# A selective-scan block: eight states scaled by ScalarE, B and C taken from the delta-rank product, a second PSUM bank for the input products

## The chip, the core and the metric

One Trainium2 chip, one core of it. TensorE (PE) multiplies and transposes, VectorE (DVE), ScalarE (ACT) and GpSimd (POOL) work on what it leaves, SyncE (SP) and POOL issue DMAs. The metric is the time of one execution on the device in microseconds (us).

## What is computed

Sixteen sequences of 512 positions and 256 channels go through a state-space (Mamba) block with a layer norm before and after it and a residual, and then through a mixture of low-rank experts. Only the first half is touched here. Cut to that:

```python
xz = layernorm(x) @ W_in.T
xc, z = split(xz)                          # 512 channels each
xc = silu(conv4(xc) + conv_b)              # causal, per channel, 4 taps
dBC = xc @ W_x.T                           # 64 delta-rank + 16 B + 16 C
delta = softplus(dBC[..., :64] @ W_dt.T + b_dt)
deltaA = exp(delta[..., None] * A)         # A = -exp(A_log), 16 states
BX = delta[..., None] * Bm[:, :, None, :] * xc[..., None]
hs = scan(h = deltaA * h + BX)             # along the sequence, per channel and state
y = einsum('bldn,bln->bld', hs, Cm) + Dp * xc
x = x + layernorm((y * silu(z)) @ W_out.T)
```

The mean that the first layer norm takes off can be taken off x, or off the columns of `W_in`: the product is the same.

## The kernel before

A **tile** is one sequence. Its 16 states times 4 chunks of 128 channels are 64 **steps**; step t is state t // 4, chunk t % 4. The loop over the 64 steps is the spine of every engine's program, and each engine executes its program in the order in which it is written:

- POOL makes `v` (u times B, position-major) for a whole state at once, four instructions, one state ahead (two buffers).
- PE turns a chunk of `v` to channel-major in PSUM (`bx_ps`, 4 transposes), and turns the scan's result `h` of five steps ago back to position-major (`ht_ps`, 4 transposes, two banks in turn). The `ht_ps` flip of a step waits until the flip two before it has been consumed.
- ACT makes `da` (deltaA) four steps ahead, and for the states in `SHARED` (7 of 16 before) it scales the flipped `h` by C into `part`.
- DVE runs the scan of the step, 128x512, and for the other states it adds the flipped `h`, scaled by C, to `y_acc`.
- POOL adds each `part` of a state to `part_sum` by an accumulating DMA of 1 MB; `SUM_AT` says in which state's turn each of these DMAs is issued. The first two shared states need one between them.

Around this spine lies, in **pieces** hung on the steps (q is a step's number), the preparation of the next tile (`prep`) and the end of the one before (`tail`). The numbers in the tables `X_IN`, `Z_IN`, `OUT`, `DT_IN`, `DT`, `BC_IN`, `U_FLIP` and so on are the steps at which a piece stands. In the order of a tile: flips of the normed x (`XN_FLIP`, q 1 and 2); flips of the finished sums (`ACC_FLIP`, 6 to 9); `X_IN`, the products that make the conv's input, one chunk of 128 channels at q 10, 13, 16 and 20 with its second half a step later; ACT then writes three scaled copies (`tap`) and the fourth (`xc`) out of PSUM, and POOL adds the copies, shifted (`CONV`, three instructions a chunk, q 16 to 28). At q = 28 ACT waits for all twelve of these and takes SiLU of `xc` and of the gate, with a table load on either side. Then PE multiplies by `W_x` (`DT_IN`, `BC_IN`) and `W_dt` (`DT`), ACT takes the softplus (`SOFTPLUS`, q 37, 40, 43, 46: four activations a chunk), POOL makes delta and u (`DELTA`), PE flips u (`U_FLIP`), and `Z_IN` makes the gate's input. POOL norms the x of two tiles ahead at q 53, 55, 57 and 62 (`NORM`).

All products of the pieces go to the two banks of `side`. Before, `X_IN` uses bank 0 alone, so chunk c's product waits until ACT has copied chunk c - 1 out. B and C come from 16 products with `xc` as the stationary operand (`BC_IN`, four each at q 37, 39, 40, 42). The mean of the layer norm is off the columns of `w_in` (centred once at the start by four DVE subtractions, after PE has multiplied by a matrix of 1/256, which waits for the first tile's whole preparation); `NORM` therefore only multiplies by 1/std.

After the 16 tiles the expert phase runs; it is not touched.

## Time and profile before

| | us |
|---|---|
| median of 3 runs | 3082.77 |
| lowest and highest | 3081.71, 3086.36 |
| the profiled execution | 3089.21 |
| its span (first to last instruction) | 3087.2 |
| period of a tile in the middle of the trace | 108.1 |

| busy, share of the span | PE | DVE | ACT | POOL |
|---|---|---|---|---|
| whole execution | 94% | 84% | 66% | 61% |

The period is read from the same instruction in two tiles that follow each other: ACT's SiLU of `xc` starts at 97.6 us in the first tile and at 1612.5 in the fifteenth, 14 periods of 108.2. Setup lasts to about 56 us, the sixteen tiles to about 1800, the expert phase takes the rest. A busy share over the whole execution mixes these; what counts for the change is the tile, and within it which engine waits at which step. Times in a timeline are the start and the length of an instruction, and in brackets how long the engine was idle before it and what released it. Instructions of one engine overlap a little, so lengths add up to slightly more than the distance of the starts.

### The profile page before, as it was taken

How to read it: one execution, taken by the hardware profiler on the slowest of the kernel's cores; microseconds unless marked ns; L12 is line 12 of the kernel's file. 1: busy time of each engine (PE TensorE's matmuls, PEld its weight loads, DVE VectorE, ACT ScalarE, POOL GpSimd, SP SyncE). 2: the span in 40 equal slices, each digit the busy share in tenths (PEclk: the TensorE clock that was granted, in tenths of full speed). 3: DMA queues.
4: the chain of work that ended last, by engine and by line, in shares of the span. 5: the costliest groups of instructions: out<-in, count | busy, mean ns of one | idle time of the engine just before them, and what ended most of it. 6: DMA issues, size and time to landing. Idle time of an engine off the chain costs nothing.

```text
span 3087.2 us, 51879 instructions
## 1 busy us (share of the span) xinstructions
PE 2890.9 (94%) x17232; PEld 2308.7 (75%) x17232; DVE 2598.2 (84%) x3652; ACT 2025.1 (66%) x3298; POOL 1893.3 (61%) x2050
## 2 busy tenths in 40 slices
PE   8899999999999899999999789999999999999997
PEld 5677777777777777777777678888888888888886
DVE  6999999999999999999999977777777777777765
ACT  5887888888788788878888544444444444444443
POOL 2778787777878777787877444444444444444444
PEclk9999999999999999999999999999999999999999
DMA  1323432432343243334324230000000000000000
GB/s 46 69 56 76 89 69 62 90 68 64 76 90 67 64 90 62 69 76 85 68 61 100 62 98 15 21 21 21 21 21 21 21 21 21 21 21 21 15 14 21
DMA packets 67156, 160.35 MB, mean 52 GB/s; under 512 B 4113, under 2 KB 53521, under 8 KB 54225
## 3 DMA queue, kind: packets, MB, share of 16 engines
q0 software_dynamic: 13680, 99.62, 16.3%
q1 hardware_dynamic: 53216, 57.41, 5.7%
q8 instruction: 146, 2.39, 0.3%
q14 instruction: 114, 0.93, 0.1%
HBM read 40.62 MB, written 16.78 MB: 19 GB/s over the span
## 4 chain that ended last, share of the span: by engine, by line
PE 65%; DVE 17%; issue 10%; ACT 5%; POOL 1%; DVEq 0%; DMA 0%; ACTq 0%; POOLq 0%
PE bx_ps L1766 19%; PE side L807 11%; PE ht_ps L812 9%; PE bx_ps L812 8%; DVE h L714 6%; PE ht_ps L1766 5%; PE side L1770 5%; DVE y_acc L700 5%; PE bx_ps L1770 4%; PE side L895 2%; ACT da L531 2%; ACT tap L450 1%; DVE f_rw L1605 1%; DVE f_a_parts L1724 1%; DVE f_a L1718 1%
## 5 line engine op out<-in xcount | busy, mean ns | idle before, releaser
L714 DVE TENSOR_TENSOR_SCAN h<-da,bx_ps 128x512 f32<-128x512 f32 x1024 | 1220.4, 1209 | 87.8 <-PE bx_ps L812 44.0
L382 POOL TENSOR_SCALAR v<-u_t,bc 128x512 f32<-128x512 f32 x1024 | 715.0, 792 | 154.3 <-PE bx_ps L812 101.9
L1376 POOL TENSOR_TENSOR f_aw<-f_a,f_rw_all 128x512 f32<-128x512 f32 x256 | 336.3, 1314 | 670.3 <-DVE f_a L1718 389.0
L812 PE MATMUL ht_ps<-ident,h 128*128 128x128 f32 x4096 | 630.4, 277 | 93.8 <-DVE y_acc L700 69.2
L531 ACT ACTIVATE da<-delta,a_neg 128x512 f32<-128x512 f32 x1024 | 700.6, 720 | 5.2 <-DVE h L714 5.1
L812 PEld LDWEIGHTS bx_ps<-ident,v 128*128 128x128 f32 x4096 | 488.8, 142 | 246.7 <-issue 157.2
L812 PE MATMUL bx_ps<-ident,v 128*128 128x128 f32 x4096 | 626.0, 276 | 18.9 <-POOL v L382 18.7
L812 PEld LDWEIGHTS ht_ps<-ident,h 128*128 128x128 f32 x4096 | 465.7, 142 | 146.0 <-DVE h L714 92.7
L1724 DVE TENSOR_TENSOR f_a_parts<-f_a,f_a_parts 128x512 fp32r<-128x512 f32 x256 | 246.1, 962 | 221.1 <-ACT f_a_parts L1494 221.0
L700 DVE SCALAR_TENSOR_TENSOR y_acc<-ht_ps,bc,y_acc 128x512 f32<-128x512 f32 x512 | 372.5, 728 | 1.6 <-PE ht_ps L812 1.5
L549 ACT ACTIVATE part<-ht_ps,bc 128x512 f32<-128x512 f32 x384 | 262.8, 684 | 123.6 <-PE ht_ps L812 118.9
L1494 ACT ACTIVATE f_a_parts<-f_a 128x512 fp32r<-128x512 f32 x256 | 162.0, 633 | 262.6 <-DVE f_a L1718 137.4
L807 PE MATMUL side<-xn_t,w_in 128*128 128x512 f32 x480 | 250.0, 602 | 35.6 <-ACT xc_zs L452 31.2
L1488 ACT ACTIVATE f_silu<-bx_ps 128x512 f32<-128x512 f32 x256 | 153.6, 600 | 178.9 <-PE bx_ps L1766 99.1
L322 POOL TENSOR_TENSOR xc_zs<-xc_zs,tap 128x511 f32<-128x511 f32 x180 | 209.5, 1168 | 47.4 <-ACT xc_zs L452 41.5
L1718 DVE TENSOR_TENSOR f_a<-f_silu,bx_ps 128x512 f32<-128x512 f32 x256 | 174.9, 683 | 67.1 <-PE bx_ps L1766 47.1
L1378 POOL TENSOR_TENSOR f_aw<-f_aw 128x512 f32<-128x512 f32 x128 | 207.6, 1622 | 10.0
L1766 PE MATMUL ht_ps<-f_a_parts,f_a 128*128 128x512 f32 x768 | 207.9, 405 | 2.2 <-DVE f_a_parts L1724 2.2
L1478 ACT ACTIVATE f_aw_parts<-f_aw 128x512 fp32r<-128x512 f32 x128 | 80.9, 632 | 196.6 <-POOL f_aw L1378 196.6
L1770 PEld LDWEIGHTS side<-f_w_down,f_aw_parts 128*128 128x128 f32 x1536 | 200.6, 190 | 12.1 <-DVE f_aw_parts L1705 1.3
L1766 PE MATMUL bx_ps<-f_x_t,f_w_up 128*128 128x512 f32 x768 | 208.4, 406 | 0.3 <-ACT f_silu L1488 0.3
L369 POOL DMA_DIRECT2D part_sum<-part x95 | 83.7, 881 | 198.1 <-ACT part L549 188.2
(222 smaller groups left out, 4727.3 us busy)
## 6 DMA issues: line engine op xcount, KB each, us to landing
part_sum<-part POOLq DMA_DIRECT2D x95, 1024.0 KB, 7.0
xs<-in_x SPq DMA_DIRECT2D x16, 512.0 KB, 8.4
xr<-in_x SPq DMA_DIRECT2D x16, 512.0 KB, 4.0
x_between<-xr SPq DMA_DIRECT2D x16, 512.0 KB, 2.9
f_xg<-x_between SPq DMA_DIRECT2D x16, 512.0 KB, 3.9
f_xr<-x_between SPq DMA_DIRECT2D x16, 512.0 KB, 4.9
out<-f_o SPq DMA_DIRECT2D x16, 512.0 KB, 2.9
w_in<-in_w_in SPq DMA_DIRECT2D x1, 1024.0 KB, 6.2
```

The source lines that it names most:

```text
L322: nc.gpsimd.tensor_tensor(xc[:, par, c, back:T], xc[:, par, c, back:T], tap[:, c % 2, TAPS - 1 - back, 0:T - back], ALU.add).then_inc(conv ...
L382: nc.gpsimd.tensor_scalar(v[:, n % 2, j], u_t[:, par, j], bc[:, par, j, n:n + 1], 1.0, ALU.mult, ALU.mult).then_inc(v_ready, 1)
L531: nc.scalar.activation(da[:, n % 2, i], delta[:, par, i], ACT.Exp, scale=a_neg[:, i, n:n + 1])\
L549: nc.scalar.activation(to, ht_ps[i % 2], ACT.Copy, scale=scale).then_inc(part_ready, 1)
L700: nc.vector.scalar_tensor_tensor(y_acc[:, i], ht_ps[i % 2], scale, y_acc[:, i], ALU.mult, ALU.add).then_inc(y_done, 1)
L714: nc.vector.tensor_tensor_scan(h[:, n % 2, i], da[:, n % 2, i], bx_ps[i][:, :], 0.0, ALU.mult, ALU.add).then_inc(scan_done, 1)
L807: return nc.tensor.matmul(out, lhs, rhs, start=start, stop=stop)
L812: last = nc.tensor.transpose(out[:, i * P:(i + 1) * P], b, ident[:, :])
L1376: nc.gpsimd.tensor_tensor(aw[:, k], a[:, k], rw_all[par][:, k], ALU.mult).then_inc(aw_step, 1)
L1724: nc.vector.tensor_tensor(a_parts[:, k, 1], a[:, k], a_parts[:, k, 0].bitcast(F32), ALU.subtract).then_inc(al_ready, 1)
L1766: return nc.tensor.matmul(out_, lhs, rhs, start=start, stop=stop)
L1770: return nc.tensor.matmul(out_, lhs, rhs, start=start, stop=True, skip_group_check=True)
```

## The change

- ACT scales eight states, 3 is new among them; DVE adds eight instead of nine. There are seven accumulating DMAs a tile instead of six, and four of them stand in another state's turn.
- `W_x` is multiplied as a whole: `DT_IN` makes 96 rows instead of 64, `dt_raw` holds B and C as rows 64 to 95, and four transposes at q = 38 (`flip_bc`) take the place of the 16 products of `BC_IN`.
- Chunk 1 of `X_IN` goes to bank 1 of `side` (`x_bank`), so chunk 1 waits for nothing and chunk 2 for the copies of chunk 0.
- POOL's `NORM` subtracts the mean and multiplies by 1/std; the centring of `w_in` is gone.
- The setup of the first tile is in another order: `dt_raw` is copied before the second tile's statistics are turned into 1/std, the B/C products after the delta product are gone, and each flip of u stands ahead of the gate's product of the next number.

```diff
-SHARED = ((0, 1, 6, 7, 9, 12, 14), (0, 1, 6, 7, 9, 12, 14), (0, 1, 6, 7, 9, 12, 14), (0, 1, 6, 7, 9, 12, 14))
+SHARED = ((0, 1, 3, 6, 7, 9, 12, 14),) * DC
-SUM_AT = (6, 9, 11, 12, 14, 16)
+SUM_AT = (4, 6, 9, 10, 12, 15, 16)
...
-    BC_IN = (37, 39, 40, 42)
+    BC_IN = 38
...
+    def x_bank(c):
+
+        return c % 2 if c < 2 else 0
...
-                nc.gpsimd.tensor_scalar(xs[:, j], xs[:, j], rstd[:, j:j + 1], 1.0,
-                                        ALU.mult, ALU.mult).then_inc(xn_done, 1)
+                nc.gpsimd.tensor_scalar(xs[:, j], xs[:, j], mv[:, j, 0:1], rstd[:, j:j + 1],
+                                        ALU.subtract, ALU.mult).then_inc(xn_done, 1)
...
-                nc.scalar.activation(dt_raw[:, :], side[0:DTR, 0], ACT.Copy).then_inc(dt_raw_ready, 1)
+                nc.scalar.activation(dt_raw[:, :], side[0:DTR + 2 * NS, 0], ACT.Copy).then_inc(dt_raw_ready, 1)
...
+        act.wait_ge(dtr_done, 1)
+        nc.scalar.activation(dt_raw[:, :], side[0:DTR + 2 * NS, 0], ACT.Copy).then_inc(dt_raw_ready, 1)
         norm(1, RSTD)
-        act.wait_ge(dtr_done, 1)
-        nc.scalar.activation(dt_raw[:, :], side[0:DTR, 0], ACT.Copy).then_inc(dt_raw_ready, 1)
...
-        for half in range(2):
-            dve.wait_ge(w_in_mean, half + 1)
-            for e in range(MC):
-                cols = slice(half * DI, (half + 1) * DI)
-                nc.vector.tensor_tensor(w_in[:, e, cols], w_in[:, e, cols], ht_ps[half], ALU.subtract).then_inc(w_in_centred, 1)
...
+        def flip_bc():
+            pass_waits(pe, pe_passed)
+            for j in range(TT):
+                last = nc.tensor.transpose(side[:, 1, j * 2 * NS:(j + 1) * 2 * NS],
+                                           dt_raw[DTR:DTR + 2 * NS, j * P:(j + 1) * P],
+                                           ident[DTR:DTR + 2 * NS, DTR:DTR + 2 * NS])
+            last.then_inc(bc_done, 1)
...
-                    pe.wait_ge(tap_ready, DC * s + c)
+                    pe.wait_ge(tap_ready, DC * s + max(0, c - 1 if c < DC - 1 else c))
                 if e in range(MC):
-                    last = mm(side[:, 0], w_in[:, e, c * P:(c + 1) * P], xn_t[:, e], e == 0, e == MC - 1)
+                    last = mm(side[:, x_bank(c)], w_in[:, e, c * P:(c + 1) * P], xn_t[:, e], e == 0, e == MC - 1)
...
-                last = mm(side[0:DTR, 0], w_x[:, c, 0:DTR], xc[:, par, c], c == 0, c == DC - 1)
+                last = mm(side[0:DTR + 2 * NS, 0], w_x[:, c], xc[:, par, c], c == 0, c == DC - 1)
...
-            if q in BC_IN:
-                j = BC_IN.index(q)
+            if q == BC_IN:
...
-                for c in range(DC):
-                    last = mm(side[:, 1, j * 2 * NS:(j + 1) * 2 * NS], xc[:, par, c, j * P:(j + 1) * P],
-                              w_x[:, c, DTR:DTR + 2 * NS], c == 0, c == DC - 1)
-                if j == TT - 1:
-                    last.then_inc(bc_done, 1)
+                pe.wait_ge(dt_raw_ready, s + 1)
+                flip_bc()
...
+                if not (isinstance(s, int) and s >= SEQS - 2):
+                    pe.wait_ge(tap_ready, DC * (s + 2) + 2)
...
-            first_bc(0)
+            keep_warm(ht_ps[1], 8)
             pe.wait_ge(dt_raw_ready, 1)
             for c in range(DC):
-                mm(bx_ps[c][:, :], w_dt[:, c * P:(c + 1) * P], dt_raw[:, :], True, True).then_inc(dt_done, 1)
-            for j in range(1, TT):
-                first_bc(j)
+                mm(bx_ps[c][:, :], w_dt[:, c * P:(c + 1) * P], dt_raw[0:DTR, :], True, True).then_inc(dt_done, 1)
+            flip_bc()
             first_u(0)
             first_z(0)
+            first_u(1)
             first_z(1)
-            first_u(1)
+            first_u(2)
             first_z(2)
             keep_warm(bx_ps[0], 8)
-            first_u(2)
+            first_u(3)
             first_z(3)
-            keep_warm(bx_ps[0], 8)
-            first_u(3)
-            pe.wait_ge(z_raw_ready, DC)
-            pe.wait_ge(means_ready, 1)
-            for half in range(2):
-                for e in range(MC):
-                    last = mm(ht_ps[half], means[:, :], w_in[:, e, half * DI:(half + 1) * DI], e == 0, e == MC - 1)
-                last.then_inc(w_in_mean, 1)
```

The order of POOL's program in the second tile, from the `v` of state 4 (asked for at step 16) to that of state 7: `v` is L382 before and L383 after, a conv addition L322 and L323, an accumulating DMA L369 and L370. Before:

```order
L382 TENSOR_SCALAR v<-u_t,bc 128x512 x4
L322 TENSOR_TENSOR xc_zs<-xc_zs,tap 128x511
L322 TENSOR_TENSOR xc_zs<-xc_zs,tap 128x510
L322 TENSOR_TENSOR xc_zs<-xc_zs,tap 128x509
L322 TENSOR_TENSOR xc_zs<-xc_zs,tap 128x511
L382 TENSOR_SCALAR v<-u_t,bc 128x512 x4
L322 TENSOR_TENSOR xc_zs<-xc_zs,tap 128x510
```

and after:

```order
L383 TENSOR_SCALAR v<-u_t,bc 128x512 x4
L323 TENSOR_TENSOR xc_zs<-xc_zs,tap 128x511
L323 TENSOR_TENSOR xc_zs<-xc_zs,tap 128x510
L323 TENSOR_TENSOR xc_zs<-xc_zs,tap 128x509
L323 TENSOR_TENSOR xc_zs<-xc_zs,tap 128x511
L370 DMA part_sum<-part 128x2048
L383 TENSOR_SCALAR v<-u_t,bc 128x512 x4
```

A DMA has come between the fourth conv addition and the `v` of state 5. The other DMA of this stretch, after the eleventh conv addition, stands where it stood.

PE's program in the same tile from the delta product of chunk 0 (q = 36) to that of chunk 1 (q = 39): `side<-dt_raw,w_dt` is the delta product, `side<-w_x,xc_zs` a quarter of the B/C products. Before:

```order
L807 MATMUL side<-dt_raw,w_dt 128x512
L812 MATMUL bx_ps<-ident,v 128x128 x4
L812 MATMUL ht_ps<-ident,h 128x128 x4
L807 MATMUL side<-w_x,xc_zs 128x32 x4
L812 MATMUL bx_ps<-ident,v 128x128 x4
L812 MATMUL ht_ps<-ident,h 128x128 x4
L812 MATMUL bx_ps<-ident,v 128x128 x4
L812 MATMUL ht_ps<-ident,h 128x128 x4
L807 MATMUL side<-w_x,xc_zs 128x32 x4
L807 MATMUL side<-dt_raw,w_dt 128x512
```

and after:

```order
L803 MATMUL side<-dt_raw,w_dt 128x512
L808 MATMUL bx_ps<-ident,v 128x128 x4
L808 MATMUL ht_ps<-ident,h 128x128 x4
L808 MATMUL bx_ps<-ident,v 128x128 x4
L808 MATMUL ht_ps<-ident,h 128x128 x4
L814 MATMUL side<-ident,dt_raw 128x32 x4
L808 MATMUL bx_ps<-ident,v 128x128 x4
L808 MATMUL ht_ps<-ident,h 128x128 x4
L803 MATMUL side<-dt_raw,w_dt 128x512
```

The four groups of four products (two of them here, two behind the second delta product) are gone, and one group of four transposes of 32 rows stands at q = 38.

ACT's program in the same tile around the copies of chunks 2 and 3 of the conv's input (`tap`, `xc_zs`). Before:

```order
L531 ACTIVATE da<-delta,a_neg 128x512 x3
L450 ACTIVATE tap<-side,conv_w 128x512 x3
L452 ACTIVATE xc_zs<-side,conv_b,conv_w 128x512
L531 ACTIVATE da<-delta,a_neg 128x512 x4
L450 ACTIVATE tap<-side,conv_w 128x512 x3
```

and after:

```order
L532 ACTIVATE da<-delta,a_neg 128x512 x3
L550 ACTIVATE part<-ht_ps,bc 128x512
L450 ACTIVATE tap<-side,conv_w 128x512 x3
L452 ACTIVATE xc_zs<-side,conv_b,conv_w 128x512
L532 ACTIVATE da<-delta,a_neg 128x512
L550 ACTIVATE part<-ht_ps,bc 128x512
L532 ACTIVATE da<-delta,a_neg 128x512
L550 ACTIVATE part<-ht_ps,bc 128x512
L532 ACTIVATE da<-delta,a_neg 128x512
L550 ACTIVATE part<-ht_ps,bc 128x512
L532 ACTIVATE da<-delta,a_neg 128x512
L450 ACTIVATE tap<-side,conv_w 128x512 x3
```

The four scalings of state 3 (`part`) have come in at steps 17 to 20, one ahead of chunk 2's copies and three between them and chunk 3's.

## Rows read from the trace of the kernel before

**Rows 1.** Busy us (instructions) of PE, PEld, DVE, ACT, POOL; then PE's clock, DMA.

```profile
708.70:816.70 108.00, 99.30 (x680) 78.11 (x680) 101.86 (x121) 90.16 (x146) 82.56 (x104) 1.00 0.34 73
717.10:746.90 29.80, 27.73 (x181) 22.28 (x180) 27.39 (x31) 24.05 (x38) 26.59 (x32) 1.00 0.13 26
746.90:768.00 21.10, 19.98 (x129) 13.98 (x127) 19.96 (x34) 20.99 (x31) 10.92 (x15) 1.00 0.33 66
779.50:816.00 36.50, 32.39 (x232) 26.02 (x232) 36.25 (x39) 29.27 (x52) 25.95 (x39) 1.00 0.48 93
1690.00:1790.00 100.00, 74.58 (x497) 62.97 (x495) 98.14 (x141) 57.06 (x94) 53.70 (x82) 0.90 0.34 78
```

**Rows 2.** ACT's idle time before its SiLU of xc (L462): releaser: us, times.

```profile
  POOL xc_zs L322: 10.6, 15
```

**Rows 3.** ACT's timeline: chunk 1's copies, SiLU, and two waits behind it.

```profile
724.72 1.85 ACT L450 ACTIVATE tap<-side,conv_w 128x512 f32<-128x512 f32 x3 [0.68 <-PE side L807]
...
746.92 1.92 ACT L462 ACTIVATE xc_zs<-xc_zs 128x2048 f32<-128x2048 f32 x1 [0.59 <-POOL xc_zs L322]
...
768.50 0.69 ACT L489 ACTIVATE work_a<-side,b_dt 128x512 f32<-128x512 f32 x1 [0.48 <-PE side L807]
...
775.06 0.69 ACT L549 ACTIVATE part<-ht_ps,bc 128x512 f32<-128x512 f32 x1 [1.03 <-PE ht_ps L812]
```

**Rows 4.** POOL's timeline from the first conv addition to the DMA before SiLU.

```profile
721.70 3.61 POOL L322 TENSOR_TENSOR xc_zs<-xc_zs,tap 128x511 f32<-128x511 f32 x3 [0.57 <-ACT xc_zs L452]
727.31 1.28 POOL L322 TENSOR_TENSOR xc_zs<-xc_zs,tap 128x511 f32<-128x511 f32 x1 [2.00 <-ACT xc_zs L452]
...
739.87 2.44 POOL L322 TENSOR_TENSOR xc_zs<-xc_zs,tap 128x511 f32<-128x511 f32 x2 [0.25 <-ACT xc_zs L452]
742.25 0.88 POOL L369 DMA_DIRECT2D part_sum<-part  x1
742.91 2.94 POOL L382 TENSOR_SCALAR v<-u_t,bc 128x512 f32<-128x512 f32 x4
```

**Rows 5.** DVE's timeline, steps 18 and 19: start us, us, instruction.

```profile
731.95 0.73 DVE L700 SCALAR_TENSOR_TENSOR y_acc<-ht_ps,bc,y_acc 128x512 f32<-128x512 f32 x1
732.59 1.21 DVE L714 TENSOR_TENSOR_SCAN h<-da,bx_ps 128x512 f32<-128x512 f32 x1
```

**Rows 6.** PE's timeline: chunk 1 of X_IN, one B/C group, flips, step 56.

```profile
721.76 1.10 PE L807 MATMUL side<-xn_t,w_in 128*128 128x512 f32 x2 [1.03 <-ACT xc_zs L452]
...
763.75 0.98 PE L807 MATMUL side<-w_x,xc_zs 128*128 128x32 f32 x8
764.57 0.63 PE L812 MATMUL bx_ps<-ident,v 128*128 128x128 f32 x4
765.04 0.60 PE L812 MATMUL ht_ps<-ident,h 128*128 128x128 f32 x4
...
793.87 0.60 PE L812 MATMUL bx_ps<-ident,v 128*128 128x128 f32 x4
```

**Rows 7.** POOL's timeline: the `v` of state 14, behind the norms of steps 53, 55.

```profile
788.41 2.70 POOL L382 TENSOR_SCALAR v<-u_t,bc 128x512 f32<-128x512 f32 x4
```

**Rows 8.** POOL's costs by line: NORM before; a like instruction that also subtracts.

```profile
L338 POOL TENSOR_SCALAR xs<-xs,rstd 128x256 f32<-128x256 f32 x56 | 29.7, 538 | 0.0
L1359 POOL TENSOR_SCALAR f_xg<-f_xg,f_xg_mv,f_xg_rstd 128x256 f32<-128x256 f32 x4 | 4.9, 1213 | 0.4 <-ACT f_xg_rstd L1412 0.4
```

**Rows 9.** Setup: timelines of ACT, PE, POOL; a stretch with columns as in 1.

```profile
27.06 0.30 ACT L429 ACTIVATE lnv<-mv,eps 128x4 f32<-128x4 f32 x1 [0.69 <-DVE mv L667]
...
27.51 0.58 ACT L622 ACTIVATE dt_raw<-side 64x512 f32<-64x512 f32 x1
...
33.83 5.33 PE L807 MATMUL side<-w_x,xc_zs 128*128 128x32 f32 x24
...
52.52 5.38 POOL L382 TENSOR_SCALAR v<-u_t,bc 128x512 f32<-128x512 f32 x8 [50.92 <-ACT u_t L600]
...
29.80:41.70 11.90, 11.90 (x36) 7.83 (x35) 2.77 (x4) 6.28 (x12) 0.00 (x0) 0.50 0.00 0
```

More of the change, by code:

```diff
@@ L126, in mamba_phase @@
     xc, zs = xc_zs[:, :, 0], xc_zs[:, :, 1]
-    dt_raw = sb("dt_raw", [DTR, T])
+    dt_raw = sb("dt_raw", [DTR + 2 * NS, T])
     bc = sb("bc", [P, 2, TT, 2 * NS])
@@ L449, in prep @@
                     for k in range(TAPS - 1):
-                        nc.scalar.activation(tap[:, c % 2, k], side[:, 0], ACT.Copy, scale=conv_w[:, c, k:k + 1])\
+                        nc.scalar.activation(tap[:, c % 2, k], side[:, x_bank(c)], ACT.Copy, scale=conv_w[:, c, k:k + 1])\
                             .then_inc(tap_step, 1)
-                    nc.scalar.activation(xc[:, par, c], side[:, 0], ACT.Identity, bias=conv_b[:, c:c + 1],
+                    nc.scalar.activation(xc[:, par, c], side[:, x_bank(c)], ACT.Identity, bias=conv_b[:, c:c + 1],
                                          scale=conv_w[:, c, TAPS - 1:TAPS]).then_inc(tap_ready, 1)
@@ L868, in prep @@
                     pe.wait_ge(relu_ready, DC * s + c)
-                mm(side[:, 0], w_dt[:, c * P:(c + 1) * P], dt_raw[:, :], True, True).then_inc(dt_done, 1)
+                mm(side[:, 0], w_dt[:, c * P:(c + 1) * P], dt_raw[0:DTR, :], True, True).then_inc(dt_done, 1)
             if q in U_FLIP:
@@ L967, in first_inputs @@
                 last.then_inc(xin_done, 1)
-        def first_bc(j):
-            for c in range(DC):
-                last = mm(side[:, 1, j * 2 * NS:(j + 1) * 2 * NS], xc[:, 0, c, j * P:(j + 1) * P],
-                          w_x[:, c, DTR:DTR + 2 * NS], c == 0, c == DC - 1)
-            if j == TT - 1:
-                last.then_inc(bc_done, 1)
         def first_z(c):
@@ L993, in first_steps @@
                 pe.wait_ge(xc_ready, c + 1)
-                last = mm(side[0:DTR, 0], w_x[:, c, 0:DTR], xc[:, 0, c], c == 0, c == DC - 1)
+                last = mm(side[0:DTR + 2 * NS, 0], w_x[:, c], xc[:, 0, c], c == 0, c == DC - 1)
                 if c < DC - 1:
```

13 lines of the change are left out of this document (4 added, 9 removed).

## The prediction

> **What bounds the kernel now.** Start with busy time in one tile, in stretches, because the shares of the whole execution mix the tiles with the expert phase. Over a period DVE is busy 101.9 of 108.0 us, PE 99.3, ACT 90.2, POOL 82.6 [rows 1]. By that table DVE is the limit, and a change that relieves it should be worth what it takes off. The stretches say otherwise: no engine is the limit all the way round. The reader should see three regimes.
>
> From step 11 (717.1) to SiLU (746.9) DVE and PE are both over nine tenths busy and POOL nearly as much, 26.6 of 29.8 [rows 1]. What ends this stretch is ACT's SiLU at step 28, and ACT waited there for POOL's conv additions in all 15 tiles that have one [rows 2], 0.59 us in this one [rows 3]. POOL's program between the first conv addition and SiLU is one row of work with only two holes: 2.00 us before chunk 1's first addition and 0.25 before chunk 3's [rows 4]. So SiLU's time is set by when chunk 1's copies are there and by how much work POOL has behind them, not by DVE.
>
> From SiLU to 768.0 ACT is busy 20.99 of 21.10 us [rows 1]: two SiLUs, the table loads, then decays and scalings without a hole. Its first waits behind that are 0.48 us for the second delta product and 1.03 us for a flip of `h` [rows 3], both PE's. Here ACT is the limit, with PE just behind it.
>
> From 779.5 to 816.0, step 46 to step 6 of the next tile, DVE is busy 36.25 of 36.50 [rows 1]. There a step costs a scan and an addition, and nothing else matters.
>
> **The change part by part.** *Four additions move from DVE to ACT (state 3, steps 17 to 20).* An addition holds DVE 0.64 us, from its start at 731.95 to the scan at 732.59 [rows 5], so DVE loses 4 x 0.64 = 2.6 us of work, all of it in the first regime. DVE and PE then reach step 28 up to 2.6 us sooner. Waiting there is SiLU, which does not come sooner unless POOL does, and behind SiLU the flips of `h` wait for scalings of state 6 that ACT can only do after SiLU. So the lead is given back at steps 29 to 31. Bounds: 0 (SiLU fixed) to -2.6 a tile (all of it kept). I take 0, because of the 15 waits out of 15 [rows 2]. ACT's four scalings fall between chunk 2's and chunk 3's copies, where it is busy 24.05 of 29.8 [rows 1]; they would cost only if chunk 3's copies came later than POOL asks for them at 739.87 [rows 4].
>
> *The second bank.* PE's 1.03 us wait before chunk 1's product [rows 6] goes, but the product's second half stands behind a flip of `h` whose bank ACT frees only shortly before, so I count half of the 0.68 us that ACT waited for that product [rows 3], 0.3 us, as the gain of chunk 1's copies. Bounds 0 to 0.68.
>
> *One more DMA on POOL, at state 4.* It stands right in the conv row. The one that is there already holds POOL 0.66 us (742.25 to 742.91) and makes the four `v` behind it 2.94 us long where the others take 2.70 [rows 4, 7]: 0.90 us. POOL thus starts chunk 1's additions 0.3 us sooner, loses 0.9, and can absorb the 0.25 us hole: SiLU comes 0.90 - 0.32 - 0.25 = about 0.3 us **later**. With the other ends (0.68 gained, or nothing and the hole kept) it is -0.05 to +0.9.
>
> *B and C.* Four groups of products, 0.82 us each (763.75 to 764.57 [rows 6]), make way for one group of four transposes at 0.47 or less (764.57 to 765.04 [rows 6]): PE has 2.8 us less between steps 37 and 42. What is late next is ACT, which then has its own work to do without the waits of 0.48 and 1.03 us [rows 3]. The first goes whole; of the second I count 0.7, since the flip still needs DVE's additions of state 8 before it. Together -1.2 us; bounds 0 (the flip is held elsewhere) and -1.5. The 96-row product costs what the 64-row one costs, its moving side being the same 512 columns. The copy of 96 rows likewise. `flip_bc` needs `dt_raw`, which the delta product of step 36 has waited for already, so nothing new is queued behind it on PE.
>
> *Moved DMAs.* State 12's goes behind POOL's `v` of state 15 and stops holding it; state 7's comes 3 steps earlier, behind chunk 0's delta and u. Neither stands before a `v` that PE then waits for. `OUT` now waits for chunk 1's copies, which end one activation behind 724.72 + 1.85 [rows 3], ahead of step 18. Nothing for these.
>
> *NORM with subtraction.* No row of before shows it on `xs`; the nearest is the expert phase's norm on POOL, the same operation on the same shape: 1.21 us against 0.54 [rows 8]. Four of them make POOL up to 2.7 us longer a tile. Two stand before the `v` of state 14, which ends at 788.41 + 2.70 = 791.1 [rows 7] and is asked for by PE at 793.87 [rows 6]: 2.8 us of cover against 1.35 us; the third and fourth come where state 12's DMA no longer stops POOL. I take nothing, and keep 2.7 as the bound. The Trainium skill (GPSIMD Engine Reference, 4.1 Engine selection) says that an elementwise instruction with one input runs at about line rate on GpSimd; by that the subtraction would be free and this bound 0. The trace disagrees: one input, 1.21 against 0.54 us.
>
> *Setup.* The 24 B/C products that held PE for 5.33 us leave the path. `dt_raw` is copied when ACT is free, at 27.06 - 0.69 = 26.4 instead of 27.5 [rows 9], 1.1 us. The flips of u no longer stand behind two gate products, and the centring, which DVE did between the first `v` (52.52) and the first scan, is gone. Together 6.4 us and one to four more; PE ran at half its clock from 29.8 to 41.7 [rows 9], and whether it will do so again is open. I take -8, bounds -5 and -10.
>
> *The last tile* has no next one to prepare, hence no conv row, and DVE is busy 98.1 of 100.0 us [rows 1]. There the additions taken off DVE count: -2, bounds 0 and -2.6.
>
> **The sum.** Fifteen tiles prepare a next one: 15 x (0.3 - 1.2) = -13.5. With setup and the last tile -13.5 - 8 - 2 = -23.5 us. On the profiled execution's own 3089.2 that gives 3065.7; its 6.4 us above the median of 3082.8 are not the change's, so I forecast 3082.8 - 23.5 = 3059.3, say **3059**. Its own range, from the bounds of chunk 1, B/C and setup: 15 x (-1.55) - 10 - 2.6 = -36 to 15 x (-0.4) - 5 = -11, that is 3047 to 3072.
>
> **The rivals.** *A: DVE is the limit all round, and the lead is kept.* Then a tile gains 2.6 + 1.2 = 3.8 us: 15 x 3.8 + 8 + 2 = 67, 3016 us. For it: DVE's 101.9 of 108.0, and a SiLU wait of 0.6 us that looks small. Against it: the wait is in every tile, and POOL has no hole left to close. It would come true if POOL's additions became shorter while DVE is less busy. The Trainium skill (Perfetto Trace Analysis, Identifying the Most-Contended Engine) would have the engine with the highest occupancy optimized first; by that rule this is the forecast. The stretches of [rows 1] speak against it in two regimes of three, and the same page grants that the limit may change over time.
>
> *B: slower, because POOL becomes the limit.* Place: steps 53 to 62. Price: 0.9 us for the DMA and 2.7 for the four norms, less 0.3 for chunk 1's earlier start and the 1.2 gained at B and C: about +2 us in each of the 14 tiles with a norm, +28, less setup and last tile, 10: +18, 3101 us. It decides once the `v` of state 14 ends more than 1.4 us later, relative to PE, than the two dearer norms alone make it; PE then waits, and DVE, which has no slack there, with it. For it: the norm's price is real. Against it: the cover worked out above, and that the third and fourth norm take the place of a wait.
>
> *C: nothing reaches the end in the tile.* The 1.03 us wait stays because the flip is held by DVE's additions, and the DMA costs its 0.9 in full: 15 x (0.9 - 0.48) = +6, less 10: -4, 3079 us. In this case the change doesn't do in the tile what it says, and only setup shows.
>
> **How the numbers follow.** Forecast 0.54, A 0.20, B 0.12, C 0.14. Two tenths of a per cent, 6 us, is about what a measurement of this kernel can tell from no change. Faster by more: the forecast, A, and a part of C, 0.76; within: 0.12; slower: B, 0.12. For eight in ten the range reaches from near A to C: 3020 to 3082, which leaves out B and the far end of A.
>
> **What would show it.** Right: the period falls from 108.1 to about 107.2; ACT still waits for POOL before SiLU, longer than 0.6 us since ACT comes earlier; DVE's idle time grows behind step 28; ACT's waits at steps 40 and 43 are nearly gone; POOL's first `v` starts near 44.5 instead of 52.5 us. Wrong: SiLU starts over 1 us earlier relative to step 11 (A), or PE waits for `v` at step 56 (B). A norm on POOL of 0.5 us would end B; additions on POOL that take less than before would make A.

## The result, and the profile after

The changed kernel takes 3062.5 us (median of four runs, 3060.9 to 3063.1), the kernel before beside it 3083.7: the ratio is 0.9924, with a 95% interval of 0.991 to 0.9938. It is faster by 21 us; 23.5 were forecast. A second measurement of the same pair, made later beside two experiments, gave 3062.4 against 3087.3, a ratio of 0.992 [0.9908, 0.9933].

The profiled run of the changed kernel took 3060.9 us, with a span of 3058.8. Its span is 28.4 us shorter than that of before, which overstates the change by some 4 to 7 us: the profiled run of before was 5.5 us above the median of 3083.7. Terms are compared below by what is the same from tile to tile in both traces, not by the ends of the spans.

Busy time by stretch comes first, as in [rows 1] (start and end, length, then PE, PEld, DVE, ACT and POOL busy with their counts, PE's clock, the DMAs' share, GB/s). The stretches are a tile, step 11 to SiLU, SiLU to just before the second delta product, the steps behind step 46, and a part of setup:

```profile
694.00:801.10 107.10, 96.13 (x653) 75.14 (x654) 99.59 (x117) 92.31 (x151) 86.53 (x105) 1.00 0.40 84
702.30:732.50 30.20, 28.55 (x188) 22.88 (x187) 26.23 (x28) 26.25 (x42) 27.64 (x33) 1.00 0.29 60
732.50:753.40 20.90, 18.37 (x118) 13.12 (x117) 18.86 (x33) 20.74 (x32) 10.92 (x16) 1.00 0.34 69
764.30:801.10 36.80, 32.40 (x232) 25.80 (x231) 36.55 (x40) 29.51 (x52) 29.08 (x39) 1.00 0.48 96
...
27.00:39.00 12.00, 10.10 (x35) 4.61 (x34) 7.27 (x13) 11.56 (x21) 0.00 (x0) 1.00 0.00 1
```

The reader is to see three things. DVE lost 2.3 us of work a tile and PE 3.2, but the tile became only 0.8 to 1.1 us shorter (0.8 by the mean of the fourteen periods, 1.05 by their median); ACT gained 2.2 us of work and POOL 4.0. Between step 11 and SiLU, DVE is no longer full (26.2 of 30.2 us), and that stretch did not become shorter. In setup, PE's clock is at full level (1.00) in this execution, where before it stood at half from 29.8 to 41.7 [rows 9].

The next rows are ACT's, as in [rows 2, 3]: the idle time before SiLU of xc (releaser: us, times), then its timeline (start, length, instruction, and in brackets the idle time before it and what ended it).

```profile
  POOL xc_zs L323: 26.6, 15
```

```profile
709.79 1.84 ACT L450 ACTIVATE tap<-side,conv_w 128x512 f32<-128x512 f32 x3 [0.53 <-PE side L803]
...
732.56 1.92 ACT L462 ACTIVATE xc_zs<-xc_zs 128x2048 f32<-128x2048 f32 x1 [1.72 <-POOL xc_zs L323]
...
753.36 0.67 ACT L490 ACTIVATE work_a<-side,b_dt 128x512 f32<-128x512 f32 x1
...
759.37 0.69 ACT L550 ACTIVATE part<-ht_ps,bc 128x512 f32<-128x512 f32 x1 [0.52 <-PE ht_ps L808]
```

SiLU waits for POOL in all 15 tiles still, and for 1.77 us a tile in the mean (26.6 / 15) where it was 0.70. The wait of 0.48 us before the second delta product is gone, and that of 1.03 us for a flip is 0.52.

POOL's conv row, which answers to [rows 4]:

```profile
706.94 3.60 POOL L323 TENSOR_TENSOR xc_zs<-xc_zs,tap 128x511 f32<-128x511 f32 x3 [0.32 <-ACT xc_zs L452]
712.38 1.29 POOL L323 TENSOR_TENSOR xc_zs<-xc_zs,tap 128x511 f32<-128x511 f32 x1 [1.85 <-ACT xc_zs L452]
713.60 0.88 POOL L370 DMA_DIRECT2D part_sum<-part  x1
714.26 2.93 POOL L383 TENSOR_SCALAR v<-u_t,bc 128x512 f32<-128x512 f32 x4
...
731.19 1.34 POOL L323 TENSOR_TENSOR xc_zs<-xc_zs,tap 128x509 f32<-128x509 f32 x1
```

The seventh DMA stands right behind chunk 1's first addition, and behind chunk 1 the row has no hole left. The hole of 0.25 us before chunk 3 is closed; the one before chunk 1 shrank from 2.00 to 1.85 us.

This table is worked out from the timelines. Each tile is cut at chunk 0's first copy, at SiLU of xc and at the copy of B/C, and the medians over the tiles are shown; the rest is the median period less the first two columns, the wait is the mean of the fifteen, and the last column is what the span holds behind the 15th SiLU. The experiments' kernels, which follow, are in it too.

| us | copy of chunk 0 to SiLU | SiLU to B/C copy | rest of the tile | ACT's wait before SiLU | first SiLU | span behind 15th SiLU |
|---|---|---|---|---|---|---|
| before | 27.81 | 28.73 | 51.60 | 0.70 | 97.61 | 1474.7 |
| changed | 28.20 | 27.40 | 51.49 | 1.77 | 86.83 | 1468.7 |
| changed, again (e11) | 28.24 | 27.40 | 51.5 | 1.81 | 86.48 | 1470.4 |
| seven states (e1) | 27.34 | 27.40 | 51.73 | 1.63 | 85.57 | 1473.3 |
| B/C in the tile (e2) | 28.19 | 28.32 | 51.47 | 1.77 | 87.56 | 1470.3 |
| one bank (e3) | 28.33 | 27.40 | 51.46 | 0.96 | 88.43 | 1471.2 |
| norm without subtraction (e5) | 28.19 | 27.40 | 51.49 | 1.77 | 86.76 | 1468.7 |
| short additions (e4) | 27.08 | 27.40 | 51.47 | 0.66 | 86.83 | 1469.3 |
| setup only (e6) | 27.80 | 28.33 | 51.49 | 0.71 | 86.00 | 1474.5 |
| row cleared (e7) | 26.51 | 27.40 | 51.51 | 0 | 84.26 | 1468.6 |
| row cleared, seven (e8) | 25.80 | 27.62 | 51.78 | 0 | 83.21 | 1475.7 |
| before, 96 columns (e9) | 27.79 | 28.32 | 51.5 | 0.70 | 97.18 | 1473.2 |
| row cleared, eight in the last (e10) | 25.80 | 27.62 | 51.6 | 0 | 83.50 | 1468.4 |

### The profile page after: what moved, and what is told of

The parts are those of the page before. It is cut to its first block, busy times and chain, and to the rows that moved or that the text cites. A ratio compares the mean times of both kernels' runs of the same rounds, so it can differ in the third digit from the quotient of the medians.

```text
span 3058.8 us, 51061 instructions
## 1 busy us (share of the span) xinstructions
PE 2824.5 (92%) x16776; PEld 2254.1 (74%) x16776; DVE 2553.6 (83%) x3584; ACT 2052.0 (67%) x3362; POOL 1944.9 (64%) x2065
## 4 chain that ended last, share of the span: by engine, by line
PE 39%; DVE 7%; issue 2%; ACT 1%; POOL 1%; DMA 0%; DVEq 0%; POOLq 0%; ACTq 0%
PE bx_ps L1751 19%; PE ht_ps L1751 5%; PE side L1755 5%; PE bx_ps L1755 5%; DVE h L715 1%; PE ht_ps L808 1%; PE bx_ps L808 1%; DVE f_rw L1590 1%; DVE f_a_parts L1709 1%; DVE y_acc L701 1%; DVE f_a L1703 1%; PE side L803 1%; ACT f_a_parts L1479 1%; DVE f_top_sum L1586 1%; DVE f_select L1601 1%
## 5 line engine op out<-in xcount | busy, mean ns | idle before, releaser
L383 POOL TENSOR_SCALAR v<-u_t,bc 128x512 f32<-128x512 f32 x1024 | 714.7, 794 | 144.0 <-PE bx_ps L808 104.0
L532 ACT ACTIVATE da<-delta,a_neg 128x512 f32<-128x512 f32 x1024 | 708.0, 722 | 1.5 <-DVE h L715 1.4
L550 ACT ACTIVATE part<-ht_ps,bc 128x512 f32<-128x512 f32 x448 | 310.0, 692 | 122.6 <-PE ht_ps L808 122.4
L701 DVE SCALAR_TENSOR_TENSOR y_acc<-ht_ps,bc,y_acc 128x512 f32<-128x512 f32 x448 | 324.8, 725 | 0.9 <-PE ht_ps L808 0.9
L323 POOL TENSOR_TENSOR xc_zs<-xc_zs,tap 128x511 f32<-128x511 f32 x180 | 212.8, 1190 | 41.5 <-ACT xc_zs L452 35.6
L1755 PE MATMUL side<-f_w_down,f_aw_parts 128*128 128x256 f32 x1536 | 203.4, 282 | 0.9 <-DVE f_aw_parts L1690 0.9
```

Of the source, the lines that this page charges most:

```text
L323: nc.gpsimd.tensor_tensor(xc[:, par, c, back:T], xc[:, par, c, back:T], tap[:, c % 2, TAPS - 1 - back, 0:T - back], ALU.add).then_inc(conv ...
L383: nc.gpsimd.tensor_scalar(v[:, n % 2, j], u_t[:, par, j], bc[:, par, j, n:n + 1], 1.0, ALU.mult, ALU.mult).then_inc(v_ready, 1)
L532: nc.scalar.activation(da[:, n % 2, i], delta[:, par, i], ACT.Exp, scale=a_neg[:, i, n:n + 1])\
L550: nc.scalar.activation(to, ht_ps[i % 2], ACT.Copy, scale=scale).then_inc(part_ready, 1)
L701: nc.vector.scalar_tensor_tensor(y_acc[:, i], ht_ps[i % 2], scale, y_acc[:, i], ALU.mult, ALU.add).then_inc(y_done, 1)
L1755: return nc.tensor.matmul(out_, lhs, rhs, start=start, stop=True, skip_group_check=True)
```

## The experiments

**State 3 back on DVE (e1).** The changed kernel with seven scaled states and six DMAs at their old places:

```diff
-SHARED = ((0, 1, 3, 6, 7, 9, 12, 14),) * DC
+SHARED = ((0, 1, 6, 7, 9, 12, 14),) * DC
-SUM_AT = (4, 6, 9, 10, 12, 15, 16)
+SUM_AT = (6, 9, 11, 12, 14, 16)
```

> The changed kernel with state 3 back on DVE and six DMAs at their old places; bank, B/C, norm and setup as changed. Theory (POOL's conv row sets SiLU; the four additions taken off DVE are worth nothing before SiLU): POOL's row is 0.9 us shorter, so SiLU comes about 0.8 us earlier relative to step 11 than in the changed kernel, and only the last tile pays 2.6 us: 15 x (-0.8) + 2.6, 3053 us. Rival A (DVE is the limit all round): 15 x 2.6 us more, 3101 us.

Measured: 3055.4 us, ratio 0.9899 [0.9886, 0.9913], faster than the changed kernel although DVE has the four additions again. SiLU comes 0.86 us earlier in each tile (27.34 against 28.20). POOL's row in this kernel's timeline shows why:

```profile
706.30 1.27 POOL L323 TENSOR_TENSOR xc_zs<-xc_zs,tap 128x511 f32<-128x511 f32 x1 [1.85 <-ACT xc_zs L452]
707.55 2.70 POOL L383 TENSOR_SCALAR v<-u_t,bc 128x512 f32<-128x512 f32 x4
710.21 4.66 POOL L323 TENSOR_TENSOR xc_zs<-xc_zs,tap 128x510 f32<-128x510 f32 x4
```

From chunk 1's first addition to the block of four there are 3.91 us (706.30 to 710.21); in the changed kernel, with the DMA between, the same two instructions are 4.54 us apart (712.38 to 716.92), and the block of four itself takes 4.88 instead of 4.66. Together that is 0.85 us, the whole difference of SiLU. Behind SiLU 0.24 us of it are given back (51.73 against 51.49), so that a tile is 0.62 us shorter with seven states. Rival A falls with this run: relieving DVE of state 3 is worth next to nothing in these tiles, and its price on POOL is paid.

**B/C back in the tiles (e2).** The changed kernel, but in the fifteen prepared tiles B and C are multiplied one by one as before, on their old steps:

```diff
-    BC_IN = 38
+    BC_IN = (37, 39, 40, 42)
...
-                flip_bc()
+                for c in range(DC):
+                    last = mm(side[:, 1, j * 2 * NS:(j + 1) * 2 * NS], xc[:, par, c, j * P:(j + 1) * P],
+                              w_x[:, c, DTR:DTR + 2 * NS], c == 0, c == DC - 1)
```

> The changed kernel with the 16 B/C products back inside the tiles (the 96-row product stays, its B/C rows unused there; setup as changed). Theory (ACT is the limit behind SiLU once PE has 2.8 us less): the distance from SiLU to the scan of step 46 goes from 31.2 back to 32.6 us, 15 x 1.3, 3082 us. Rival C (the waits at steps 40 and 43 are held by DVE's additions): no change, 3062 us.

Measured: 3073.0 us, ratio 0.9959 [0.9946, 0.9973], between the two expectations. SiLU to the copy of B/C becomes 28.32 us, 0.92 longer than in the changed kernel: 15 x 0.92 = 13.8 us by the trace, 10.6 by the medians. So the gain is on the path, and rival C falls, but it is smaller than the 1.2 us a tile that I gave it. The table shows what is missing: 28.32 is still 0.41 below the 28.73 of before, with the same products at the same steps. What remained changed there was the delta-rank product, 96 columns wide instead of 64.

**Setup and norm alone (e6).** The kernel before with the changes of setup, the norm with its subtraction, and the 96-column product; its tiles keep seven states, one bank, and B/C one by one:

```diff
-                nc.gpsimd.tensor_scalar(xs[:, j], xs[:, j], rstd[:, j:j + 1], 1.0,
-                                        ALU.mult, ALU.mult).then_inc(xn_done, 1)
+                nc.gpsimd.tensor_scalar(xs[:, j], xs[:, j], mv[:, j, 0:1], rstd[:, j:j + 1],
+                                        ALU.subtract, ALU.mult).then_inc(xn_done, 1)
...
-                last = mm(side[0:DTR, 0], w_x[:, c, 0:DTR], xc[:, par, c], c == 0, c == DC - 1)
+                last = mm(side[0:DTR + 2 * NS, 0], w_x[:, c], xc[:, par, c], c == 0, c == DC - 1)
...
-            first_bc(0)
+            keep_warm(ht_ps[1], 8)
...
-            for j in range(1, TT):
-                first_bc(j)
+            flip_bc()
```

> Seven states, B/C products and one bank as before inside the tiles; only the norm, the centring and the setup as changed. Theory: the first SiLU comes 10.8 us earlier, as in the changed kernel, and the tiles keep their 108.2 us: 3083.7 - 10.8 = 3073 us. Rival (the earlier start is lost in the first tile): 3083 us.

Measured: 3071.1 us, ratio 0.9953 [0.9938, 0.9967]. First SiLU stands at 86.00 instead of 97.61 us, and SiLU to the B/C copy at 28.33 instead of 28.73, which is not setup's. By the traces the two make 11.6 + 15 x 0.40 = 17.6 us, by the medians 15.0.

**Only the 96 columns (e9).** The kernel before with the delta-rank product of a prepared tile over all columns of `w_x`; nobody reads the added rows:

```diff
-                last = mm(side[0:DTR, 0], w_x[:, c, 0:DTR], xc[:, par, c], c == 0, c == DC - 1)
+                last = mm(side[0:DTR + 2 * NS, 0], w_x[:, c], xc[:, par, c], c == 0, c == DC - 1)
```

> The kernel before with one edit: the four delta-rank products of a prepared tile multiply all 96 columns of w_x instead of 64 (the rows of B and C that they give are not used; B/C are still multiplied one by one). Theory (a 64-column stationary side costs more a product than a 96-column one, 1.00 against 0.86 us start to start): SiLU to the B/C copy falls from 28.73 to about 28.3 us, 15 x 0.4 = 6 us, ratio 0.998. Rival (both cost the same, and the 0.4 us seen with the setup alone comes from elsewhere): 28.7 us, ratio 1.000.

Measured: 3080.1 us (11 runs) against 3087.3 (15 runs), ratio 0.9979 [0.997, 0.9988], and 28.32 us from SiLU to the copy of B/C. A product that does more is faster. (With e6 it would follow that setup by itself is worth 15.0 - 7.2 = 7.8 us by the medians. The intervals of the two runs leave some 5 us of room about that. In the two traces the first SiLU is 11.2 us earlier with the new setup, 86.00 against 97.18, and the periods and the end behind it are 3.6 us longer; why, no run shows.) By instruction and shape, PE's list of costs (busy us, mean ns of one) reads, in the kernel before and then in this one:

```profile
L807 PE MATMUL side<-xc_zs,w_x 128*64 128x512 f32 x128 | 68.6, 618 | 0.2 <-ACT xc_zs L587 0.2
```

```profile
L807 PE MATMUL side<-xc_zs,w_x 128*96 128x512 f32 x120 | 61.3, 592 | 0.0
```

The mean understates it. PE's timeline of before, around one delta-rank group, and then the same place in this kernel:

```profile
751.64 1.07 PE L807 MATMUL side<-xc_zs,w_x 128*64 128x512 f32 x2
752.65 0.66 PE L812 MATMUL bx_ps<-ident,v 128*128 128x128 f32 x4
```

```profile
747.62 1.02 PE L807 MATMUL side<-xc_zs,w_x 128*96 128x512 f32 x2
748.48 0.60 PE L812 MATMUL bx_ps<-ident,v 128*128 128x128 f32 x4
```

From the group's start to that of the next instruction it is 1.01 us with 64 columns and 0.86 with 96; in the 60 groups of the tiles it is 1.00 throughout in the one trace and 0.86 in the other. The timeline of PE's weight loads at the same two places, before first:

```profile
751.64 0.19 PEld L807 LDWEIGHTS side<-xc_zs,w_x 128*64 128x64 f32 x2 [0.17 <-issue]
752.64 0.42 PEld L812 LDWEIGHTS bx_ps<-ident,v 128*128 128x128 f32 x4 [0.81 <-issue]
```

```profile
747.51 0.27 PEld L807 LDWEIGHTS side<-xc_zs,w_x 128*96 128x96 f32 x2
748.05 0.14 PEld L812 LDWEIGHTS bx_ps<-ident,v 128*128 128x128 f32 x1 [0.27 <-issue]
```

With 64 columns the load comes no sooner than its product, and the next instruction's load only when the group is over. With 96 the load starts 0.11 us ahead of its product, beside the flip in front of it, and the next instruction's load 0.43 us before the group ends. The Trainium skill (TensorE: Matmul & The Clock Gate, LDWEIGHTS (loading the stationary operand)) has the time of a weight load grow with its columns. The records of the loads agree, 0.19 against 0.27 us for two; the time from start to start goes the other way, so by that rule alone the change of width would have been a small loss. Why the loads around a product of 64 columns do not run beside others is not shown.

**One bank (e3).** The changed kernel with all of X_IN on one bank:

```diff
-        return c % 2 if c < 2 else 0
+        return 0
-                    pe.wait_ge(tap_ready, DC * s + max(0, c - 1 if c < DC - 1 else c))
+                    pe.wait_ge(tap_ready, DC * s + c)
```

> The changed kernel with X_IN on one bank again. Theory (PE's two waits of 1.03 us lie beside other work; only chunk 1's copies come 0.2 to 0.3 us later on POOL's row): 15 x 0.25, 3066 us. Rival (PE's waits lie on the path, two in each tile): 15 x 2.06, 3093 us.

Measured: 3060.8 us, ratio 0.9918 [0.9905, 0.9932], which can't be told from the changed kernel. By the table the bank brings SiLU 0.13 us earlier (28.33 to 28.20) with eight states, and 0.46 us (27.80 in e6 to 27.34 in e1) with seven. I had expected 0.2 to 0.3 us and 3066: the first is half of that, the second nearly twice. (This run's first SiLU is late, at 88.43, for another reason: PE's clock in its setup, to which the last section comes back.)

**Norm without the subtraction (e5).** The instruction has its old, cheaper form, and the mean stays in:

```diff
-                nc.gpsimd.tensor_scalar(xs[:, j], xs[:, j], mv[:, j, 0:1], rstd[:, j:j + 1],
-                                        ALU.subtract, ALU.mult).then_inc(xn_done, 1)
+                nc.gpsimd.tensor_scalar(xs[:, j], xs[:, j], rstd[:, j:j + 1], 1.0,
+                                        ALU.mult, ALU.mult).then_inc(xn_done, 1)
```

> The changed kernel whose NORM only multiplies by 1/std from the third sequence on; the mean is left in. POOL has 4 x 0.7 us less a tile. Theory (covered by the 2.8 us that the v of state 14 has in hand): no change, 3062 us within 3. Rival B (POOL is the limit at steps 53 to 62): 14 x 2.7 us less, 3025 us.

Measured: 3061.7 us, ratio 0.9918 [0.9905, 0.9932]. POOL's costs by line, in the changed kernel and then in this one (busy us, mean ns):

```profile
L339 POOL TENSOR_SCALAR xs<-xs,mv,rstd 128x256 f32<-128x256 f32 x56 | 68.0, 1215 | 0.0
```

```profile
L339 POOL TENSOR_SCALAR xs<-xs,rstd 128x256 f32<-128x256 f32 x56 | 26.5, 481 | 0.0
```

So 41.5 us of POOL's work reach no end, and rival B falls. In the changed kernel's POOL timeline the `v` of state 14 ends at 773.98 + 2.69 = 776.7 and PE does not wait for it.

**Shorter additions (e4).** Chunk 2's three additions run over 8 columns instead of some 510:

```diff
+                    to = T if c != 2 else back + 8
...
-                    nc.gpsimd.tensor_tensor(xc[:, par, c, back:T], xc[:, par, c, back:T],
-                                            tap[:, c % 2, TAPS - 1 - back, 0:T - back], ALU.add).then_inc(conv_step, 1)
+                    nc.gpsimd.tensor_tensor(xc[:, par, c, back:to], xc[:, par, c, back:to],
+                                            tap[:, c % 2, TAPS - 1 - back, 0:to - back], ALU.add).then_inc(conv_step, 1)
```

> The changed kernel with the three conv additions of chunk 2 cut to 8 columns, so part of the conv is left out and POOL has about 3 us less in the row before SiLU. Theory (POOL's row sets SiLU): ACT's wait there, 1.7 us a tile, goes and each tile is that much shorter until ACT itself is late: 15 x 1.7, 3037 us. Rival A (the wait at SiLU is harmless, DVE sets the tile): 3062 us.

Measured: 3046.1 us, ratio 0.987 [0.9854, 0.9886]. The wait at SiLU falls from 1.77 to 0.66 us and the time follows, 15 x 1.1 = 16.5 us: POOL's row is what sets SiLU. Not all of POOL's saved time arrives, because in its timeline the row now waits for chunk 3's copies:

```profile
714.83 0.20 POOL L324 TENSOR_TENSOR xc_zs<-xc_zs,tap 128x8 f32<-128x8 f32 x1
716.75 2.45 POOL L324 TENSOR_TENSOR xc_zs<-xc_zs,tap 128x511 f32<-128x511 f32 x2 [1.71 <-ACT xc_zs L453]
```

**The row cleared (e7).** If POOL's row sets SiLU, then what can stand elsewhere should. The changed kernel with chunk 3's additions a step earlier, so that the last of them no longer stands behind the `v` of state 7, and with the second DMA in the row moved from the turn of state 6 to that of state 7:

```diff
-SUM_AT = (4, 6, 9, 10, 12, 15, 16)
+SUM_AT = (4, 7, 9, 10, 12, 15, 16)
-    CONV = ((16, 17, 18), (19, 20, 21), (22, 23, 24), (26, 27, 28))
+    CONV = ((16, 17, 18), (19, 20, 21), (22, 23, 24), (25, 26, 27))
```

> The changed kernel with chunk 3's conv additions at steps 25, 26 and 27 and state 3's DMA in state 7's turn, so that neither that DMA nor the v of state 7 stands before the last addition on POOL. Theory (POOL's row sets SiLU): the row ends over 3 us earlier, ACT's wait of 1.7 us goes, and from then on ACT's own work sets SiLU: 15 x 1.7, 3037 us. Rival (the v of state 7 is what PE needs next, and it comes later now): 3062 us or more.

Measured: 3034.3 us, ratio 0.9835 [0.982, 0.985], 28 us less than the changed kernel, with the same work. In POOL's timeline of this kernel chunk 3's last addition ends ahead of the `v`, and the DMA behind it; in ACT's, SiLU follows its table load at once:

```profile
714.25 4.66 POOL L323 TENSOR_TENSOR xc_zs<-xc_zs,tap 128x509 f32<-128x509 f32 x4
718.88 2.69 POOL L383 TENSOR_SCALAR v<-u_t,bc 128x512 f32<-128x512 f32 x4
721.52 0.83 POOL L370 DMA_DIRECT2D part_sum<-part  x1
```

```profile
719.37 1.28 ACT L462 ACT_TABLE_LOAD   x1
720.66 1.91 ACT L462 ACTIVATE xc_zs<-xc_zs 128x2048 f32<-128x2048 f32 x1
```

**The row cleared, with seven states (e8).** As e7, with state 3 back on DVE:

```diff
-SHARED = ((0, 1, 3, 6, 7, 9, 12, 14),) * DC
+SHARED = ((0, 1, 6, 7, 9, 12, 14),) * DC
-SUM_AT = (4, 7, 9, 10, 12, 15, 16)
+SUM_AT = (7, 9, 11, 12, 14, 16)
```

> As e7_row with seven states on ACT and six DMAs. Theory (once POOL's row no longer sets SiLU, what DVE has to do before step 28 does, so the four additions count): 0.7 us a tile and 2.6 in the last slower than e7_row, 3050 us. Rival (state 3 on ACT is worth nothing in any case): as e7_row, 3037 us.

Measured: 3036.0 us, ratio 0.9837 [0.9822, 0.9852], the same as e7. My theory, that state 3 on ACT pays as soon as POOL no longer holds SiLU, falls. In neither does ACT wait for POOL at SiLU. Without the four scalings it has time left ahead of chunk 3's copies, in ACT's timeline of this kernel:

```profile
707.02 1.84 ACT L450 ACTIVATE tap<-side,conv_w 128x512 f32<-128x512 f32 x3 [2.00 <-PE side L803]
```

In e7 the same wait is 0.50 us. SiLU comes 0.71 us earlier (25.80 against 26.51), of which 0.22 and 0.27 us are given back behind it. So in the tile eight states cost 0.2 us, and what they gain is all in the last column of the table: 1468.6 against 1475.7. (Some of these 7.1 us belong to this one execution: PE's clock stood at half from 1654.8 to 1661.6 us in its last tile, twice as long as in the other kernels with seven states; over all traces the two kinds are some 5 us apart.)

**Eight states in the last tile alone (e10).** The core of the edit:

```diff
+SEVEN, EIGHT = (0, 1, 6, 7, 9, 12, 14), (0, 1, 3, 6, 7, 9, 12, 14)
+def states(m):
+    return EIGHT if m == SEQS - 1 else SEVEN
+def sum_at(m):
+    return (4, 7, 9, 10, 12, 15, 16) if m == SEQS - 1 else (7, 9, 11, 12, 14, 16)
```

> The reordered kernel with seven scaled states in the first fifteen tiles and eight in the last one. Theory (scaling state 3 on ACT pays only in the last tile, which prepares no next one): the tiles of the kernel with seven states throughout (15th SiLU near 1561) and the end of the one with eight (1469 us behind it): about 7 us below seven states throughout, 3029 us, ratio 0.9815. Rival (the two ends differ for another reason, or the last tile takes back what the earlier ones won): 3034 to 3036, ratio 0.9835.

Measured: 3032.5 us (3029.3 to 3034.1), ratio 0.9827 [0.9814, 0.984]. The trace shows what the theory says: e8's tiles (15th SiLU at 1559.1, in e8 at 1560.8, in e7 at 1563.8) and e7's end (1468.4 us behind it). The time does not decide: the interval reaches from the theory's ratio of 0.9815 to the rival's 0.9835. The median is the lowest here, 30 us below the changed kernel, but its 1.8 and 3.5 us below e7 and e8 lie within the intervals.

**The changed kernel again (e11).**

> The changed kernel itself once more, beside the two others on the same chip, so that its ratio rests on a second job: 0.9924 as in the first, 3062 within 3 us. If it lies nearer 3055, the gap to the seven-state kernel is a matter of chips and not of state 3; if it stays, that gap of 7 us holds.

Measured: 3062.4 us, ratio 0.992 [0.9908, 0.9933], and a table row that repeats the first within 0.1 us in the tile. So its 7 us to the seven-state kernel (e1) stay; on e1's own chip, e3 and e5, both with eight states, are 5 and 6 us above it. By the traces it is 15 x 0.62 = 9.3 us in the tiles, less the 4.6 us that eight states gain in the last one.

## Why the prediction was right, and where its terms were off

The forecast was 3059, and the likeliest case is the one that came: SiLU held by POOL, a little later than before, and the gain behind it. That the number came so near is in part luck, since setup and the last tile were both rated too low, and the traces' terms add up to more than the medians show. Its terms, by the table:

| term | forecast | the traces |
|---|---|---|
| copy of chunk 0 to SiLU, a tile | +0.3 | +0.39 |
| SiLU to B/C copy, a tile | -1.2 | -1.33 |
| rest, a tile | 0 | -0.11 |
| setup | -8 | -10.8, 0.9 of it not the change's |
| last tile | -2 | about -4.6 |

Tiles: 15 x -1.05 would be -15.8; one tile of the changed kernel's trace was 3 us longer than the median (in it PE waited 2.15 us before the flips of the finished sums, and its clock stood at half for 3.4 us, from 477.5), others by less, and the sum as it ran is -13 (forecast -13.5). The three, -13, -10.8 and -4.6, make the 28.4 of the two spans; by the medians 21 to 25 of them are the change's. The upper end of the sum's own range does not follow from the bounds given: +0.9 at SiLU with 0 at B/C would be 15 x 0.9 - 5 = +8.5, 3091 us and not 3072; 3062.5 lies inside either.

**SiLU is set by POOL's row: right**, and the base of all else. It decided between 3059 and rival A's 3016. The DMA cost 0.86 us (e1 against the changed kernel) where 0.90 had been read from a row for another DMA. The four additions taken off DVE did turn into waits, but only a part of them at the place worked out. The larger part came among state 3's own steps, ahead of SiLU: there ACT has chunk 2's copies between the first two scalings, PE's next flip waits for the second scaling, and DVE for the flip. The other part came behind SiLU, as forecast, where PE waits for ACT's scaling of state 6 and DVE for PE. In the changed kernel's timelines of PE and DVE, both places:

```profile
718.45 0.63 PE L808 MATMUL ht_ps<-ident,h 128*128 128x128 f32 x4 [0.52 <-ACT part L550]
...
739.03 0.63 PE L808 MATMUL ht_ps<-ident,h 128*128 128x128 f32 x4 [1.63 <-ACT part L550]
```

```profile
719.12 1.22 DVE L715 TENSOR_TENSOR_SCAN h<-da,bx_ps 128x512 f32<-128x512 f32 x1 [1.57 <-PE ht_ps L808]
...
741.42 1.22 DVE L715 TENSOR_TENSOR_SCAN h<-da,bx_ps 128x512 f32<-128x512 f32 x1 [1.51 <-PE ht_ps L808]
```

The second of these scans waited 0.61 us before, the first not at all: 1.57 and 0.90 us of the 2.6 are back. What I did not say, although it follows from the same terms, is that state 3 as a whole was a loss in the tile: 0.86 us at SiLU, against 0.24 won in the rest. The sum showed this edit only mixed with the others.

**The second bank: 0.3 us was too much**, at least beside state 3. The wait that it was to shorten went from 0.68 to 0.53 us, SiLU moved by 0.13. That the gain is 0.46 with seven states the runs show; why eight states take most of it is left open.

**B/C: the sum right, by two errors that cancel.** I gave 1.2 us to the products leaving PE; e2 says 0.92. The wait of 0.48 us went whole, as said, but of the one of 1.03 only 0.51 instead of 0.7: 0.99 together. And the sentence "the 96-row product costs what the 64-row one costs" failed: it costs less, and 0.40 us a tile came from it (e6, e9). Nothing of before showed a 96-column product, so the range should have had a term for it, of either sign.

**Setup: mis-sized, and by the traces past the bound of -10.** POOL's first `v` started at 41.42 us, against 52.52 before and 44.5 forecast. Of these 11.1 us 0.9 are not the change's: before, the first product of setup waited 1.03 us for a load and started at 12.35 us; in e9, whose setup is that of before, it started at 11.46, and the first `v` at 51.58. In the changed kernel it is 11.48, so setup is worth 10.2 us, just past the bound. The rows of the changed kernel that answer to [rows 9]:

```profile
25.51 0.59 ACT L622 ACTIVATE dt_raw<-side 96x512 f32<-96x512 f32 x1
...
26.15 3.70 PE L803 MATMUL bx_ps<-dt_raw,w_dt 64*128 64x512 f32 x8
...
41.42 4.70 POOL L383 TENSOR_SCALAR v<-u_t,bc 128x512 f32<-128x512 f32 x7 [39.82 <-ACT u_t L601]
```

The copy of the delta rank came 2.0 us earlier, that is 1.1 as forecast and the 0.9 of the load. I had left open what PE's clock would do, and put no price on it: the eight delta products took 3.70 us at full level, where they had taken 5.77 in before, most of that at half. The 2.0, these 2.1 and B/C's 5.33 us are 9.4 of the 11.1, and as the B/C products ran at half their clock throughout, a part of their 5.33 is the clock's too; the rest, flips of u no longer behind gate products and the centring, was not taken apart.

**The last tile: mis-sized, and past its bound of -2.6.** From its Y1 to the last flip of its accumulators it takes 4.65 us less with eight states than with seven (e1's trace against the changed kernel's). The additions themselves are 2.64 of it, as rated. The rest was not in the sum. Behind state 3's additions, DVE in the seven-state kernel (e1) waits for PE twice, where the changed kernel has no wait:

```profile
1678.67 1.22 DVE L715 TENSOR_TENSOR_SCAN h<-da,bx_ps 128x512 f32<-128x512 f32 x1 [0.29 <-PE bx_ps L808]
...
1680.74 1.22 DVE L715 TENSOR_TENSOR_SCAN h<-da,bx_ps 128x512 f32<-128x512 f32 x1 [0.21 <-PE ht_ps L808]
```

That accounts for 0.7 us of DVE's time from start to start. PE was late there because its clock was at half; its timeline, and the stretch with the columns of [rows 1]:

```profile
1673.22 0.63 PE L808 MATMUL ht_ps<-ident,h 128*128 128x128 f32 x4 [2.54 <-DVE y_acc L701]
...
1675.87 1.91 PE L803 MATMUL side<-w_out,work_b 128*128 128x256 f32 x4
```

```profile
1674.90:1678.20 3.30, 3.21 (x11) 2.77 (x12) 3.30 (x4) 0.00 (x0) 2.93 (x4) 0.50 0.00 0
```

The four products took 1.91 us, and 1.03 in the same timeline at full clock. Before the clock fell, PE had waited 2.54 us for an addition of state 3, where it waits 0.56 us in the changed kernel. In the traces of all five kernels with seven states in the last tile the clock stands at half at this place, some 94 to 100 us behind the 15th SiLU, each time behind a wait of 2.5 us; in those of the eight with eight states it is at full level. e8 and e10 are the nearest pair, since they differ in the last tile alone. Another 0.6 us from start to start lie at two waits of 0.21 and 0.17 later in the tile, among the router's instructions, and 0.7 near its end, whose cause I did not find.

**Norm at nothing: right** (e5). The moved DMAs were not tried alone; nothing in the stretches behind SiLU became longer. **The rivals.** A fell with e1, B with e5, C with e2. The Trainium skill (Perfetto Trace Analysis, Identifying the Most-Contended Engine) would have the engine of highest occupancy optimized first. In the tile that was DVE, 101.9 of 108.0 us; taking 2.3 us from it brought the tiles nothing (e1, e8), and moving additions and a DMA on POOL, which was busy for 82.6, brought 28 us (e7). The remark on the same page of the Trainium skill, that the limit may change over time, is what held: in the last tile, where no row of conv additions stands on POOL, the work taken off DVE counted in full and more.
